# Storing the query and key parts once instead of eight times, and moving the projections' quotients to GpSimd

**Trace summary.** One profiled execution on the slowest core, in us unless ns is written; L12 is line 12 of the kernel. 1 busy time (PEld: TensorE's weight loads), 2 busy tenths in 40 slices (PEclk: granted clock), 3 DMA queues, 4 the chain that ended last, 5 costly groups with the idle time before them and its releaser, 6 DMA issues.

```text
span 8435.7 us, 190473 instructions
## 1 busy us (share of the span) xinstructions
PE 7588.8 (90%) x70400; PEld 4898.4 (58%) x70400; DVE 7407.1 (88%) x11015; ACT 6651.4 (79%) x13815; POOL 7174.6 (85%) x6846
## 2 busy tenths in 40 slices
PE   6579999999999999999999999999999999999998
PEld 3245556556556655655655566565555656555555
DVE  7679889988988998898898899889989888988986
ACT  2378888888888888888888888888888888888885
POOL 4388888888888888888888888888888888888885
PEclk7689999999999999999999999999999999999999
DMA  3610000000000000000000000000000000000002
GB/s 84 160 44 7 15 7 15 8 6 16 7 15 7 15 7 6 15 8 15 7 18 24 8 15 8 15 7 7 15 7 15 7 15 7 7 15 7 8 6 86
DMA packets 311172, 160.64 MB, mean 19 GB/s; under 512 B 219534, under 2 KB 305124, under 8 KB 308196
## 3 DMA queue, kind: packets, MB, share of 16 engines
q1 hardware_dynamic: 310244, 148.46, 6.4%
HBM read 85.48 MB, written 62.91 MB: 18 GB/s over the span
## 4 chain that ended last, share of the span: by engine, by line
PE 27%; POOL 22%; DVE 21%; issue 16%; ACT 12%; DMA 0%; SPq 0%; DVEq 0%; POOLq 0%; ACTq 0%
DVE weights L785 9%; PE rotating_ps L645 8%; POOL pair L849 6%; DVE inverse_ps L775 5%; ACT weights_T L716 4%; POOL weights L843 4%; PE second_ps L1173 4%; PE rotating_ps L649 3%; POOL quad L851 3%; PE out_ps L660 3%; PE rotating_ps L631 3%; ACT weights L699 2%; POOL oct L855 2%; DVE f_top L1407 2%; DVE f_ntop L1412 2%
## 5 line engine op out<-in xcount | busy, mean ns | idle before, releaser
L716 ACT ACTIVATE weights_T<-rotating_ps 128x512 f32<-128x512 f32 x4096 | 2511.3, 613 | 1209.0 <-PE rotating_ps L649 1191.1
L699 ACT ACTIVATE weights<-rotating_ps,score_unit 128x512 f32<-128x512 f32 x4096 | 2895.8, 707 | 35.3 <-PE rotating_ps L631 35.3
L849 POOL TENSOR_TENSOR pair<-weights 128x1024 f32<-128x1024 f32 x1024 | 2423.1, 2366 | 485.6 <-issue 315.2
L645 PE MATMUL rotating_ps<-ident,weights 128*128 128x128 f32 x16384 | 2611.0, 282 | 241.1 <-ACT top_row L710 128.8
L645 PEld LDWEIGHTS rotating_ps<-ident,weights 128*128 128x128 f32 x16384 | 1876.4, 145 | 888.4 <-ACT weights_T L716 243.5
L758 DVE RECIPROCAL inverse_ps<-oct 128x256 f32<-128x256 f32 x1024 | 1802.7, 1760 | 386.5 <-POOL oct L855 311.7
L785 DVE CUSTOM_DVE_ANT_1 weights<-weights,inverse_ps,row_top 128x1024 f32<-128x1024 f32 x1536 | 1898.4, 1236 | 14.3 <-issue 0.7
L631 PE MATMUL rotating_ps<-k_stack,q_stack 128*128 128x512 bf16 x4096 | 1586.3, 388 | 217.8 <-ACT weights_T L716 184.5
L843 POOL TENSOR_SCALAR weights<-weights 128x1536 f32<-128x1536 f32 x1024 | 1508.9, 1474 | 94.7 <-ACT weights L699 8.9
L649 PE MATMUL rotating_ps<-top_row,minus_ones 128*128 128x512 bf16 x4096 | 1569.2, 383 | 0.0
L775 DVE TENSOR_TENSOR inverse_ps<-inverse_ps,pair 128x512 f32<-128x512 f32 x2048 | 1427.3, 697 | 125.0 <-DVE row_top L785 2.9
(11 more groups left out here) (215 smaller groups left out, 8030.6 us busy)
## 6 DMA issues: line engine op xcount, KB each, us to landing
scratch_qstack<-part SPq DMA_DIRECT2D x128, 128.0 KB
scratch_kstack<-part SPq DMA_DIRECT2D x128, 128.0 KB
k_stack<-scratch_kstack SPq DMA_DIRECT2D x16, 1024.0 KB, 5.1
q_stack<-scratch_qstack SPq DMA_DIRECT2D x512, 32.0 KB, 1.8
scratch_values<-values SPq DMA_DIRECT2D x16, 512.0 KB, 7.3
head_values<-scratch_values SPq DMA_DIRECT2D x16, 512.0 KB, 6.0
f_rope_in<-in_rope SPq DMA_DIRECT2D x64, 128.0 KB, 2.2
x_tiles<-in_x SPq DMA_DIRECT2D x8, 512.0 KB, 7.5
```

The source lines that it names most:

```text
L645: pe.matmul(out[:, j * P:(j + 1) * P], w[n % NW][:, c * P:(c + 1) * P], const["ident"][:, :], start=(j == 0), stop=False, is_transpose=Tru ...
L699: act.activation(w[n % NW][:, j * G:(j + 1) * G], bank(("S", 8 * n + j))[:, :], ACT.Square, scale=keep["unit"][:, tile, h:h + 1]).then_inc ...
L716: act.activation(pt[m % NPT][:, :], bank(("T", m))[:, :], ACT.Exp).then_inc(s["emptied"], 1)
L849: pool.tensor_tensor(pair[:, :], d[:, 0:Q2], d[:, Q2:HALF], ALU.mult).then_inc(s["pairs"], 1)
```

**Old kernel.**

| what | value |
| --- | --- |
| profiled execution: its time, its span | 8437.41 us, 8435.7 us |
| busy over the span: PE, DVE, ACT, POOL | 90%, 88%, 79%, 85% |
| first store of `values` issued (end of the v tiles) | at 146.97 us |
| stores of the last two blocks' parts issued | 400.98 us to 412.96 us |
| first load of attention issued | at 425.10 us |
| block of q or k, VectorE: L320, L330, L332 | 687, 793, 728 to 777 ns |
| block of q or k, ScalarE: L377, L381, L389, L394, L408 | 579, 682, 625, 625, 629 ns |
| block of q or k, GpSimd: L248, L242 | 1201, 1160 ns |
| tile of v, VectorE: L292, L295 | 363, 630 ns |
| tile of v, GpSimd: L227, L231, L233 | 724, 923, 722 ns |
| tile of v, ScalarE: L361 | 384 ns |
| attention, `q_stack` loads | x512, 32 KB each, 1.8 us from issue to landing |
| wait of TensorE for the first `q_stack` | 24.6 us |

**Computes.**

```python
def _yat_dense(x, w, b, alpha):
    dot = x @ w
    dist = jnp.sum(x * x, axis=-1, keepdims=True) + jnp.sum(w * w, axis=0) - 2.0 * dot
    y = dot * dot / (dist + EPS) + b
    scale = (sqrt(256) / log(257)) ** alpha
    return y * scale

q, k, v = (_yat_dense(xn, w, b, a).reshape(1, 4096, 16, 16) for each of the three)
attn = jnp.einsum('bqhd,bkhd->bhqk', q, k)
sq = attn * attn
w = sq / (sum(q*q) + sum(k*k) - 2.0 * sq + EPS)
w = jax.nn.softmax(w, axis=-1)
out = jnp.einsum('bhqk,bkhd->bqhd', w, v) @ wo + bo
```

**Modification.** The q and k parts are stored once each (three stores of a block, where eight were made), and attention loads each query tile and each head's keys with eight loads of 16 rows. For q and k, the quotient goes from VectorE to GpSimd; ScalarE applies scale and bias (the bias times the scale is made once beforehand) and writes both the float32 value and the high part. For v, the row's norm is added by ScalarE to the base, VectorE has one operation less, and the scale goes from GpSimd to ScalarE.

```diff
-PARTS_STORED = 16 * NB
+PARTS = 3
+PARTS_STORED = 16 * PARTS
 # sp_project
-            for blk, part in enumerate(part_order[n]):
-                sp.dma_start(dram[n + "stack"][c * HPC:(c + 1) * HPC, blk * DH:(blk + 1) * DH, g * G:(g + 1) * G],
+            for part in range(PARTS):
+                sp.dma_start(dram[n + "stack"][c * HPC:(c + 1) * HPC, part * DH:(part + 1) * DH, g * G:(g + 1) * G],
                              t["parts"][part][:, b, :]).then_inc(s[f"parts{b}_stored"], 16)
 # pool_project, v tiles
         pool.tensor_tensor(y[:, b, 0:D], dsq[:, b, 0:D], den[:, b, 0:D], ALU.mult).then_inc(s["v_y0"], 1)
-        pool.tensor_scalar(y[:, b, 0:D], y[:, b, 0:D], t["scale"][:, 2:3], None, ALU.mult).then_inc(s["v_scaled"], 1)
-        pool.tensor_tensor(vaug[:, i, :, 0:DH], y[...], t["brow"][...], ALU.add).then_inc(s["v_done"], 1)
+        if i:
+            add_bias(i - 1)
 # pool_project, blocks of q and k
+    def quotient(k):
+        b = k % 2
+        pool.wait_ge(s["inv"], k + 1)
+        pool.tensor_tensor(dsq[:, b, :], dsq[:, b, :], den[:, b, :], ALU.mult).then_inc(s["y0"], 1)
...
+    for k in range(NBLK + 2):
+        if k < NBLK:
+            quotient(k)
+        if 1 <= k <= NBLK:
+            rest(k - 1)
+        if k >= 2:
+            low(k - 2)
 # dve_project, v tiles
-        dve.scalar_tensor_tensor(out=den[:, b, 0:D], in0=ps[b][:, 0:D], scalar=-2.0, in1=t["wrow"][:, :],
+        dve.scalar_tensor_tensor(out=den[:, b, 0:D], in0=ps[b][:, 0:D], scalar=-2.0, in1=dd[:, b, 0:D],
                                  op0=ALU.mult, op1=ALU.add).then_inc(s["v_den"], 1)
-        dve.tensor_scalar(den[:, b, 0:D], den[:, b, 0:D], t["xsq"][:, i:i + 1], None,
-                          ALU.add).then_inc(s["v_dist"], 1)
 # dve_project, blocks of q and k
         dve.reciprocal(den[:, b, :], den[:, b, :]).then_inc(s["inv"], 1)
-        dve.tensor_tensor(y[:, b, :], dsq[:, b, :], den[:, b, :], ALU.mult).then_inc(s["y0"], 1)
-        dve.tensor_scalar(y[:, b, :], y[:, b, :], t["bcol"][n][:, c:c + 1], scale[:, i:i + 1],
-                          ALU.add, ALU.mult).then_inc(s["y"], 1)
 # act_project, v tiles
+        act.activation(t["dd"][:, b, 0:D], t["wrow"][:, :], ACT.Identity, bias=t["xsq"][:, i:i + 1]).then_inc(s["v_dist"], 1)
         act.activation(dsq[:, b, 0:D], ps[b][:, 0:D], ACT.Square).then_inc(s["v_sq"], 1)
+        if i:
+            scale_values(i - 1)
 # act_project, blocks of q and k
+    def finish(k):
+        act.wait_ge(s["y0"], k + 1)
+        if k >= 2:
+            act.wait_ge(s["rest0"], k - 1)
+            act.wait_ge(s[f"parts{b}_stored"], PARTS_STORED * (k // 2))
...
+        act.activation(y[:, b, :], dsq[:, b, :], ACT.Identity, bias=bias, scale=scale).then_inc(s["y"], 1)
+        act.activation(parts[0][:, b, :], dsq[:, b, :], ACT.Identity, bias=bias, scale=scale).then_inc(s["high"], 1)
     for k in range(NBLK):
         if k + 1 < NBLK:
             squares(k + 1)
+        finish(k)
         if k:
-            norms(k - 1)
             split_mid(k - 1)
-        act.wait_ge(s[f"parts{b}_stored"], PARTS_STORED * (k // 2))
-        act.activation(parts[0][:, b, :], y[:, b, :], ACT.Copy).then_inc(s["high"], 1)
+        norms(k)
 # sp_attend
-        sp.dma_start(t["kst"][b][:, :], dram["kstack"][h]).then_inc(s[f"k_loaded{b}"], 16)
+        for blk, part in enumerate(K_PARTS):
+            sp.dma_start(t["kst"][b][blk * DH:(blk + 1) * DH, :],
+                         dram["kstack"][h, part * DH:(part + 1) * DH, :]).then_inc(s[f"k_loaded{b}"], 16)
-        sp.dma_start(t["qst"][n % 4][:, :], dram["qstack"][h, :, i * P:(i + 1) * P]).then_inc(s[f"q_loaded{n % 4}"], 16)
+        for blk, part in enumerate(Q_PARTS):
+            sp.dma_start(t["qst"][n % 4][blk * DH:(blk + 1) * DH, :],
+                         dram["qstack"][h, part * DH:(part + 1) * DH,
+                                        i * P:(i + 1) * P]).then_inc(s[f"q_loaded{n % 4}"], 16)
```

More of the change, by code:

```diff
@@ L162 @@
 PROJECT_SEMS = """weights xn_stored values_stored parts0_stored parts1_stored
-    stats agg var normed power w_sums bv_scaled v_den v_dist v_inv den inv y0 y nsum norms_kept
-    w_squares x_norm xT v_sq x_sq dot_sq dist_base high mid y_sq
+    stats agg var normed power w_sums b_scaled v_den v_inv den inv nsum norms_kept
+    w_squares x_norm xT v_sq v_dist v_scaled x_sq dot_sq dist_base y high mid y_sq
     w_sums_ps x_turned v_dot dot x_sums norm_ps
-    sel rstd unit v_ones v_y0 v_scaled v_done rest0 low"""
+    sel rstd unit v_ones v_y0 v_done y0 rest0 low"""
 def sp_project(sp, dram, t, s, xload):
@@ L186, in sp_project @@
                      x[:, 4 * g:4 * g + 4, :]).then_inc(s["xn_stored"], 16)
-    part_order = {"q": Q_PARTS, "k": K_PARTS}
     sp.wait_ge(s["v_done"], T)
@@ L221, in pool_project, with add_bias @@
     pool.memset(vaug[:, :, :, DH:DH + 1], 1.0).then_inc(s["v_ones"], 1)
+    def add_bias(i):
+        b = i % 2
+        if i == 0:
+            pool.wait_ge(s["b_scaled"], 3)
+        pool.wait_ge(s["v_scaled"], i + 1)
+        pool.tensor_tensor(vaug[:, i, :, 0:DH], y[:, b, 0:D].rearrange("p (h d) -> p h d", h=H),
+                           t["brow"][:, :].rearrange("p (h d) -> p h d", h=H), ALU.add).then_inc(s["v_done"], 1)
     for i in range(T):
@@ L227, in pool_project, with rest, low @@
         pool.tensor_tensor(y[:, b, 0:D], dsq[:, b, 0:D], den[:, b, 0:D], ALU.mult).then_inc(s["v_y0"], 1)
-        pool.wait_ge(s["v_y0"], i + 1)
-        if i == 0:
-            pool.wait_ge(s["bv_scaled"], 1)
-        pool.tensor_scalar(y[:, b, 0:D], y[:, b, 0:D], t["scale"][:, 2:3], None, ALU.mult).then_inc(s["v_scaled"], 1)
[L232 to L242, removed]
-        if k < NBLK:
[L244 to L248, removed]
+        if i:
+            add_bias(i - 1)
+    add_bias(T - 1)
+    def quotient(k):
+        b = k % 2
+        pool.wait_ge(s["inv"], k + 1)
+        pool.tensor_tensor(dsq[:, b, :], dsq[:, b, :], den[:, b, :], ALU.mult).then_inc(s["y0"], 1)
+    def rest(k):
+        b = k % 2
+        pool.wait_ge(s["y"], k + 1)
+        pool.wait_ge(s["high"], k + 1)
+        if k >= 2:
+            pool.wait_ge(s["low"], k - 1)
+        pool.tensor_tensor(r1[:, b, :], y[:, b, :], parts[0][:, b, :], ALU.subtract).then_inc(s["rest0"], 1)
+    def low(k):
+        b = k % 2
+        pool.wait_ge(s["mid"], k + 1)
+        if k >= 2:
+            pool.wait_ge(s[f"parts{b}_stored"], PARTS_STORED * (k // 2))
+        pool.tensor_tensor(parts[2][:, b, :], r1[:, b, :], parts[1][:, b, :], ALU.subtract).then_inc(s["low"], 1)
+    for k in range(NBLK + 2):
+        if k < NBLK:
+            quotient(k)
+        if 1 <= k <= NBLK:
+            rest(k - 1)
+        if k >= 2:
+            low(k - 2)
     unit, nsum, ntmp = (a.rearrange("p t h -> p (t h)") for a in (keep["unit"][:, :, :], t["nsum"][:, :, :], t["ntmp"][:, :, :]))
@@ L282, in dve_project @@
     dve.wait_ge(s["power"], POWER_OPS)
-    dve.tensor_scalar(brow[:, :], brow[:, :], scale[:, 2:3], None, ALU.mult).then_inc(s["bv_scaled"], 1)
-    dve.wait_ge(s["w_sums"], 1)
-    dve.wait_ge(s["x_norm"], T)
+    dve.tensor_scalar(brow[:, :], brow[:, :], scale[:, 2:3], None, ALU.mult).then_inc(s["b_scaled"], 1)
+    for i, n in enumerate("qk"):
+        dve.tensor_scalar(t["bcol"][n][:, :], t["bcol"][n][:, :], scale[:, i:i + 1], None,
+                          ALU.mult).then_inc(s["b_scaled"], 1)
     for i in range(T):
         b = i % 2
+        dve.wait_ge(s["v_dist"], i + 1)
+        dve.wait_ge(s["v_dot"], i + 1)
         dve.wait_ge(s["v_sq"], i + 1)
@@ L291, in dve_project @@
             dve.wait_ge(s["v_y0"], i - 1)
-        dve.scalar_tensor_tensor(out=den[:, b, 0:D], in0=ps[b][:, 0:D], scalar=-2.0, in1=t["wrow"][:, :],
+        dve.scalar_tensor_tensor(out=den[:, b, 0:D], in0=ps[b][:, 0:D], scalar=-2.0, in1=dd[:, b, 0:D],
                                  op0=ALU.mult, op1=ALU.add).then_inc(s["v_den"], 1)
         dve.wait_ge(s["v_den"], i + 1)
-        dve.tensor_scalar(den[:, b, 0:D], den[:, b, 0:D], t["xsq"][:, i:i + 1], None,
-                          ALU.add).then_inc(s["v_dist"], 1)
-        dve.wait_ge(s["v_dist"], i + 1)
         dve.reciprocal(den[:, b, 0:D], den[:, b, 0:D]).then_inc(s["v_inv"], 1)
@@ L323, in dve_project @@
         dve.reciprocal(den[:, b, :], den[:, b, :]).then_inc(s["inv"], 1)
[L324 to L329, removed]
-        dve.tensor_tensor(y[:, b, :], dsq[:, b, :], den[:, b, :], ALU.mult).then_inc(s["y0"], 1)
-        dve.wait_ge(s["y0"], k + 1)
-        dve.tensor_scalar(y[:, b, :], y[:, b, :], t["bcol"][n][:, c:c + 1], scale[:, i:i + 1],
-                          ALU.add, ALU.mult).then_inc(s["y"], 1)
         if k:
@@ L355, in act_project, with scale_values @@
         act.activation(xT[:, c, g * G:(g + 1) * G], ps[m % 2][:, :], ACT.Copy).then_inc(s["xT"], 1)
+    def scale_values(i):
+        b = i % 2
+        act.wait_ge(s["v_y0"], i + 1)
```

(41 more changed lines are left out.)

**Forecast.** The prediction took stores to bound the q and k blocks and VectorE the v tiles. It summed 8434 - 88 (blocks) - 16 (v tiles) + 8 (attention's start) = 8338 us, and predicted 8340 us, 8 times in 10 between 8305 and 8395.

**Outcome.** Change in run time: +0.3%.

The changed kernel takes 8460.74 us (median of 7 runs, 8456.63 to 8462.87), the kernel before 8434.15 us (median of 7, 8431.9 to 8439.4). The ratio is 1.003 with a 95% interval of 1.0018 to 1.0041: slower by about 27 us. The profiled execution has a span of 8457.2 us, 21.5 us more than the 8435.7 us of before.

The account below looks back on a forecast made before the run.

Parts of the forecast that it names:

- What bound the blocks before: Blocks of q and k: bound by their stores, about 8.2 us each, with SyncE issuing 7.5 us a block.
- What binds after: Blocks of q and k after the change: engines bind, not stores; 32 blocks save 2.8 us each, about 88 us.
- a ring of engines: Blocks of q and k: VectorE, GpSimd and ScalarE work through two buffers, 4.5 us a block, about 5.4 with x's sums.
- The v tiles: Normalisation of v: VectorE binds; without its 0.63 us addition 0.5 us is saved a tile, 16 us in all.
- The start of attention: Attention's first tile: 17 load issues ahead of it instead of three, 8 us later.
- The rest of attention: Attention's query tiles: eight loads cost SyncE 5 us of a tile's 15.6 us, three tiles ahead, so hidden.
- the forecast's route to a slower kernel: Attention: issues at 1.3 us fill 10 of SyncE's 15.6 us, costing 128 us, ending at 8466 us; slower by over 0.2%: 0.05.
- A rival reading: Blocks of q and k, from the experiments: the longer chain of engines sets 9.1 us a block whatever stores do; no chance given.

**Why the prediction was wrong.**

The forecast was 8340 us (8305 to 8395); measured were 8460.74 us against 8434.15 us. The main cause of the loss is the new order of GpSimd's work: the low part of block k is made after the rest of block k+1, so the block's stores are issued one ScalarE step too late, and with two buffers of parts each store's issue and landing lie in series with every block. A block takes 9.2 us where it took 8.1 us. Giving the parts four buffers, and changing nothing else, takes the kernel from 8460.74 us to 8336.21 us; making the low part right after the rest of its own block, with two buffers, takes it to 8377.93 us.

Point by point:

- **What bound the blocks before.** The forecast read ScalarE's 138 us of waits for stores and SyncE's two bursts of eight issues as a load: 7.5 us of issue a block, of the 8.2 us that it gave a block (266 us for 32 are 8.3). That holds: from 192.7 to 386.2 us SyncE was issuing for 173.0 us. With the stores and loads changed alone the kernel took 8374.18 us against 8436.9 us, a block fell from 8.1 to 6.3 us, and VectorE was then idle only 6.9 us before its first step on 30 blocks, where it had been idle 52.1 us.
- **What binds after: the step that failed.** The forecast said that a ring of engines (a closed chain of waits through the two buffers) binds then, 4.5 us a block, 5.4 with the sums of x. It counted the stores only as work that runs beside it, 3.9 us of bytes and 2.8 us of issue a block, both shorter than that, and put their latency in the ring at nothing. But a store is in the ring through its latency, whatever its throughput, when the order puts its issue behind the next block's high part. The diff showed it: the high part of block k+2 waits on the stores of block k, and `low(k - 2)` stands behind `rest(k - 1)`. In the trace of after the chain is 1.5 us on ScalarE, 1.16 and 1.16 us on GpSimd, 1.8 us of issue and 2.5 us to landing, 8.25 us with the hand-overs; at every fourth block the sums of x delay the quotient on which the next rest waits in GpSimd's order, and it is 11.9 us. Before, the low part of a block came ahead of the next block's high part, and its stores, issued from 305.24 us on, had until 314.30 us to land:

```profile
304.06 1.15 POOL L242 TENSOR_TENSOR part<-split_rest,part 128x512 bf16<-128x512 f32 x1 [4.67 <-ACT part L394]
...
305.24 4.82 SPq L201 DMA_DIRECT2D scratch_kstack<-part  x8
305.82 0.63 ACT L408 ACTIVATE part<-yat 128x512 bf16<-128x512 f32 x1 [1.84 <-DMA scratch_qstack<-part]
...
314.30 0.63 ACT L408 ACTIVATE part<-yat 128x512 bf16<-128x512 f32 x1 [5.75 <-DMA scratch_kstack<-part]
```

- **The size of the ring without the stores.** With four part buffers a block took 5.4 us, as forecast. How far that is the forecast's own sum is not shown: it reckoned with a TensorE clock of 0.71, and 0.83 was granted from 150 to 300 us. ScalarE's two operations of scale and bias took 0.81 and 0.80 us instead of 0.63 each, 1.5 us for both instead of 1.3, too little to matter.
- **The v tiles.** 16 us were forecast from taking one VectorE operation out; the first store of the values came 17.5 us earlier (146.97 to 129.51 us).
- **The start of attention.** 8 us were forecast for 17 issues ahead of the first scores instead of three (14 more at its 0.63 us each are 8.8 us); measured, 6.5 us: 6.95 us from the first load to the first scores before, 13.45 us after, 13.0 us with the stores and loads changed alone, and 6.7 us with the arithmetic moved but eight stores and single loads kept. The eight issues of the head's keys took 3.59 us, 0.45 us each.
- **The rest of attention.** It was forecast not to notice the eight loads for each query tile. It did not: from the first scores to the end it took 8000.9 us after and 8003.7 us before. That these loads fill SyncE was the forecast's route to a slower kernel, at 8466 us. The measured time came within 6 us of that by luck, for the route played no part; SyncE still waited 2136 us for the scores behind which the query loads stand, where it had waited 3422 us.

Sum of the forecast: 8338 us. The kernel with four part buffers, which has every term of it but the late stores, took 8336.21 us, 0.9884 of the kernel before on its chip. That the two lie 2 us apart is partly luck. In its profiled execution the stage of the blocks was 82 us shorter than before where 88 were forecast, the v tiles 17.6 us (16), and the start of attention 6.1 us longer (8): 93 us gained, where the medians differ by 101 us. The other 8 us lie in attention or in the spread of the executions (8333.63 to 8352.38 us), and no trace here places them. The missing dependence was worth 117 us of the stage, more than the 94 us that the forecast expected in all.

A rival reading is that the longer way through three engines (GpSimd's quotient of 1.26 us for VectorE's 0.79 us, two ScalarE operations for one) set the slower pace. It is wrong: the kernels of 8336.21 us and 8377.93 us keep that way whole and are faster than the kernel before. With the changed kernel's arithmetic and order and eight stores put back, 4.9 us of issue in the chain instead of 1.8, the kernel took 8547.45 us, 12.3 us a block.

The Trainium skill, "DMA: Bandwidth & Descriptors", section "Rules for kernel authors", says to issue a DMA early, work, and wait for its semaphore late, so that its fixed cost is overlapped. The runs agree: issued before the next block's step, in the kernel before with three stores, they left VectorE idle only 6.9 us in 30 blocks, and issued behind it they cost 2.6 us a block (9.2 against 6.6 us with the same arithmetic and the low part in its own block). The Trainium skill, "DMA: Bandwidth & Descriptors", section "Anatomy of one DMA — SWDGE (gpsimd) path", puts that fixed cost at about 2.0 us, most of it for the confirmation of the write, for DMAs that GpSimd issues. The stores here are issued by SyncE, for which no run shows that split; about 2.5 us pass between the end of the last issue and ScalarE's start.

What stays open: the four-buffer kernel's own bound of 5.4 us a block was not taken apart by a run (ScalarE waited there 34.7 us for GpSimd's quotients, VectorE 39.7 us for ScalarE's base of the distance). Nor is it known why eight stores took up to 10.4 us to issue in the kernel before, or what pace VectorE would have there with stores that cost nothing at all.

**What to carry to other kernels.**

When work moves to another engine, write down in whose order the last operation before a store now stands, and follow the buffer once round: producer, issue, landing, next writer. If the issue comes behind the next block's step, two buffers behave like one, and a store's full latency is paid on every block (here 1.8 us of issue and 2.5 us to landing); either issue it earlier or give that one tile more buffers. And read a wait for a DMA beside what the issuing engine and the DMA engines do: here ScalarE waited 138 us for stores before and after, before with SyncE issuing for 173.0 of 193.5 us, after for 43.4 of them. The first was a load, and fewer stores shortened it until VectorE no longer felt it; the second came from an order, and fewer stores only shortened it (12.3 us a block with eight, 9.2 us with three).

**What the runs showed of the hardware.**

- Three stores of 128 KB mostly took 1.78 us to issue, 0.6 us each, when blocks were 8 to 12 us apart, and eight took 4.86 us when they were issued in the one-block chain. Close behind others it was longer. In the kernel before, the second group of eight took 10.2 us. With the stores and loads changed alone, three stores of k issued from 175.74 us on, 0.6 us after the issue of three others and one of the values, took 5.53 us. No run shows why.
- Between the end of the last of three issues and the start of the operation that waits for it, 2.3 to 2.6 us mostly passed in the changed kernel, and 2.5 to 3.1 us when a store of 512 KB of values had been issued behind it (2.9 us from 225.84 to 228.72 us). With eight stores in the same chain it was 3.1 to 4.4 us.
- The eight loads of 16 rows and 4 KB each landed in 1.6 us in the median, one load of 128 rows and 32 KB in 1.8 us; 4096 of them instead of 512 left attention's pace as it was.
- ScalarE's operation with scale and bias both read from a column took 813 and 798 ns for 128x512, where the one with the bias alone, from PSUM, took 674 ns in the same kernel and a plain copy 613 ns. The Trainium skill, "ScalarE: Activation LUTs", section "What ACT_TABLE_LOAD costs", gives a formula from which an estimate for such a tile is 706 ns with a bias read from a column, and 799 ns with the 93 ns that it adds for a second column operand. The measured 798 ns agree and the 813 ns lie a little above; the 674 ns, for an operation that reads PSUM, lie a little below.
